# Exterior-product features moved from VectorE to GpSimd, with the loop's tile preparation issued one tile ahead

**Profile.** One profiled execution on the slowest core, in us unless ns is written; L12 is line 12 of the kernel. 1 busy time (PEld: TensorE's weight loads), 2 busy tenths in 40 slices (PEclk: granted clock), 3 DMA queues, 4 the chain that ended last, 5 costly groups with the idle time before them and its releaser, 6 DMA issues. The chain is left out here.

```text
span 4674.6 us, 49665 instructions; the slowest of 8 cores (4659.5 to 4674.6 us)
## 1 busy us (share of the span) xinstructions
PE 3353.5 (72%) x14468; PEld 1306.9 (28%) x14468; DVE 1288.0 (28%) x3254; ACT 947.8 (20%) x1940; POOL 95.1 (2%) x42
## 2 busy tenths in 40 slices
PE   3334432254785788488884889989897989898896
PEld 1112212111111111111112334434343434343342
DVE  2444344324214211511114112121211112122127
ACT  0000000031451555166650101101010101011010
POOL 0000000000000000000000000000000000000000
PEclk7666655555555555555555899999999999999998
DMA  3001012200000000000003451331405051515101
GB/s 61 28 27 28 31 46 64 65 1 16 5 1 16 5 1 1 21 1 1 1 5 36 49 50 26 34 42 16 60 1 57 19 50 26 50 25 50 26 7 66
DMA packets 215022, 129.87 MB, mean 28 GB/s; under 512 B 188640, under 2 KB 188640, under 8 KB 214768
## 3 DMA queue, kind: packets, MB, share of 16 engines
q0 software_dynamic: 200944, 76.35, 14.0%
q1 hardware_dynamic: 13824, 50.34, 3.4%
HBM read 192.51 MB, written 8.39 MB: 43 GB/s over the span
## 5 line engine op out<-in xcount | busy, mean ns | idle before, releaser
L768 PE MATMUL pD<-wd_sb,ht 128*128 128x512 bf16 x2816 | 638.1, 383 | 212.6 <-DVEq L780 204.1
L446 ACT ACTIVATE PT<-pS 128x512 bf16<-128x512 f32 (+3 forms) x1280 | 613.3, 531 | 365.2 <-PE pS L436 349.5
L467 PE MATMUL pAV<-PT,Vs 128*65 128x512 bf16 (+3 forms) x1280 | 624.7, 563 | 86.5 <-DVEq L456 41.1
L749 PE MATMUL pU<-xfT,wu_sb 128*128 128x512 bf16 x2816 | 666.9, 380 | 24.7 <-DMA wu_sb<-w_up 24.7
L739 PE MATMUL pG<-xfT,wg_sb 128*128 128x512 bf16 x2816 | 668.1, 380 | 1.0 <-DVEq L718 1.0
L755 ACT ACTIVATE sG<-pG 128x512 bf16<-128x512 f32 x352 | 210.3, 597 | 1750.6 <-PE pG L739 1750.6
L758 DVE TENSOR_TENSOR ht<-sG,pU 128x512 bf16<-128x512 bf16 x352 | 241.8, 687 | 1000.2 <-PE pU L749 1000.2
L768 PEld LDWEIGHTS pD<-wd_sb,ht 128*128 128x128 bf16 x2816 | 268.6, 98 | 582.1 <-issue 285.3
L749 PEld LDWEIGHTS pU<-xfT,wu_sb 128*128 128x128 bf16 x2816 | 275.8, 98 | 358.6 <-issue 27.3
L739 PEld LDWEIGHTS pG<-xfT,wg_sb 128*128 128x128 bf16 x2816 | 276.1, 98 | 335.5 <-issue 5.1
L436 PE MATMUL pS<-LQT,JLKT 6*128 6x512 bf16 (+3 forms) x1280 | 357.6, 537 | 4.9 <-ACT PT L446 2.7
(11 more groups left out here) (110 smaller groups left out, 1382.3 us busy)
## 6 DMA issues: line engine op xcount, KB each, us to landing
wg_sb<-w_gate POOLq DMA_DIRECT2D x8, 2816.0 KB, 25.0
wu_sb<-w_up POOLq DMA_DIRECT2D x8, 2816.0 KB, 24.3
wd_sb<-w_down POOLq DMA_DIRECT2D x8, 2816.0 KB, 18.1
xa<-x_kv SPq DMA_DIRECT2D x32, 512.0 KB, 3.7
xa<-xq SPq DMA_DIRECT2D x16, 512.0 KB, 3.7
xa<-xq_prev SPq DMA_DIRECT2D x16, 512.0 KB, 3.7
xqr<-xq SPq DMA_DIRECT2D x16, 512.0 KB, 3.8
out_q<-outst SPq DMA_DIRECT2D x16, 512.0 KB, 2.6
```

The lines of the kernel that those rows point to most:

```text
L446: P.emit("scalar", lambda s, sb=sb, off=off, pslot=pslot, ncols=ncols: s.activation(PT[pslot][:, 0:ncols], pS[sb][:, off:512], AF.Exp, bia ...
L467: return te.matmul(pAV[hb][:, off:512], Vs[:, kc, h, :], PT[pslot][:, 0:ncols], start=(kc == 0), stop=(kc == K - 1))
L749: ins = te.matmul(pU[gi][:], wu_sb[:, hc * 8 + dc, :], xfT[:, dc, tc * 512:(tc + 1) * 512], start=(dc == 0), stop=(dc == 7))
L768: ins = te.matmul(pD[:, nb * 512:(nb + 1) * 512], ht_sb[:, hc, t * 128:(t + 1) * 128], wd_sb[:, hc, nb * 512:(nb + 1) * 512], start=(hc == ...
```

**Old kernel.**

| what | value |
|---|---|
| time, median of 2 runs | 4677.86 us (4677.02 to 4678.71) |
| time of the profiled execution | 4676.16 us |
| its span, slowest core | 4674.6 us |
| PE busy, whole span | 3353.5 us (72%) |
| DVE busy, whole span | 1288.0 us (28%) |
| POOL busy, whole span | 95.1 us (2%), x42 instructions |
| window 100 to 400 us: PE, DVE, POOL busy | 123.39, 122.06, 0.00 us |
| window 800 to 900 us: PE, DVE, POOL busy | 27.52, 47.39, 0.00 us |

**Computes.**

```python
def exterior(p1, p2):                      # PAIRS = (0,1)(0,2)(0,3)(1,2)(1,3)(2,3)
    parts = [p1[..., i] * p2[..., j] - p1[..., j] * p2[..., i] for i, j in _PAIRS]
    L = jnp.stack(parts, axis=-1)
    n = jnp.maximum(jnp.linalg.norm(L, axis=-1, keepdims=True), 1e-12)
    return L / n
B, T, D = x.shape                          # 4, 4096, 1024; H = 16 heads
L_q = exterior((x_bigram @ W1_q).reshape(B, T, H, 4), (x_bigram @ W2_q).reshape(B, T, H, 4))
L_k = exterior((x @ W1_k).reshape(B, T, H, 4), (x @ W2_k).reshape(B, T, H, 4))
JL_k = L_k @ _J6.T
attn = softmax(causal(einsum('bqhc,bkhc->bhqk', L_q, JL_k) * 6.0 ** -0.5))
v = (x @ W_v + b_v).reshape(B, T, H, 64)
x = layernorm(x + einsum('bhqk,bkhd->bqhd', attn, v).reshape(B, T, D) @ W_o + b_o)
x = layernorm(x + moe(x))                  # 8 experts, top 2, hidden size 1408
```

**Change tried.**

`ext_front` and `ext_back` run on GpSimd instead of VectorE, except the copy of the features out of PSUM (`kk_sb`, now two buffers) before them and the copy of the transposes behind them. The reduction over the six squares becomes five additions. In both loops the `tile_prep` of the next tile is emitted ahead of the matmuls of the present one; the matmuls wait for `xt` at the count that stands when they are emitted.

```diff
-                    P.emit("vector", lambda v: v.tensor_copy(kk_sb[:], pv_t[:, off0:off0 + 128]),
-                           waits=[("mmv", P.val("mmv"))])
-                    P.emit("vector", lambda v: v.drain())
+                    P.emit("vector", lambda v, lb=lb: v.tensor_copy(kk_sb[lb][:], pv_t[:, off0:off0 + 128]),
+                           waits=[("mmv", P.val("mmv")), ("ss", se - 1)])
+                    P.emit("vector", lambda v: v.drain(), inc="kk")
+                    first = [("kk", P.val("kk"))]
                     for c, (i, j) in enumerate(PAIRS):
-                        P.emit("vector", lambda v, i=i, j=j: v.tensor_mul(
...
+                        P.emit("gpsimd", lambda g, i=i, j=j, lb=lb: g.tensor_mul(
+                            prodA[:], kk_sb[lb][:, o1 + i: o1 + 64: 4], kk_sb[lb][:, o2 + j: o2 + 64: 4]),
+                            waits=(first if c == 0 else ()))
+                        P.emit("gpsimd", lambda g, i=i, j=j, lb=lb: g.tensor_mul(
+                            prodB[:], kk_sb[lb][:, o1 + j: o1 + 64: 4], kk_sb[lb][:, o2 + i: o2 + 64: 4]))
+                        P.emit("gpsimd", lambda g: g.drain())
+                        P.emit("gpsimd", lambda g, c=c, lb=lb: g.tensor_tensor(
+                            Lraw[lb][:, :, c], prodA[:], prodB[:], ALU.subtract))
+                        P.emit("gpsimd", lambda g: g.drain())
+                    P.emit("gpsimd", lambda g, lb=lb: g.tensor_tensor(Lsq[:], Lraw[lb][:], Lraw[lb][:], ALU.mult),
                            waits=[("rr", P.val("rr"))])
-                    P.emit("vector", lambda v: v.reduce_sum(ssb[:], Lsq[:], axis=AX.X))
-                    P.emit("vector", lambda v: v.drain())
-                    P.emit("vector", lambda v: v.tensor_scalar_max(ssb[:], ssb[:], 1e-24))
-                    P.emit("vector", lambda v: v.drain(), inc="ss")
+                    P.emit("gpsimd", lambda g: g.drain())
+                    P.emit("gpsimd", lambda g, lb=lb: g.tensor_add(prodA[:], Lsq[:, :, 0], Lsq[:, :, 1]))
+                    P.emit("gpsimd", lambda g: g.drain())
...
+                    P.emit("gpsimd", lambda g: g.tensor_add(prodA[:], prodB[:], Lsq[:, :, 5]))
+                    P.emit("gpsimd", lambda g: g.drain())
+                    P.emit("gpsimd", lambda g: g.tensor_scalar_max(ssb[:], prodA[:], 1e-24))
+                    P.emit("gpsimd", lambda g: g.drain(), inc="ss")
...
                 def ext_back(se):
-                    P.emit("vector", lambda v, lb=lb: v.tensor_scalar_mul(nrnrm[:], rnrm[lb][:], -1.0),
+                    P.emit("gpsimd", lambda g, lb=lb: g.tensor_scalar_mul(nrnrm[:], rnrm[lb][:], -1.0),
                            waits=[("rr", se + 1), ("tk", P.val("tk"))])
...
-                            P.emit("vector", lambda v, c=c, lb=lb: v.tensor_tensor(
+                            P.emit("gpsimd", lambda g, c=c, lb=lb: g.tensor_tensor(
                                 Lsc[:, :, c], Lraw[lb][:, :, c], rnrm[lb][:], ALU.mult))
-                    P.emit("vector", lambda v: v.drain(), inc="lk")
+                    P.emit("gpsimd", lambda g: g.drain(), inc="lk")
                     head_transposes(dest, col0)
...
-                for kt in range(NKT):
-                    tile_prep(kt, x_kv, kt * 128, xT, kt % 2, [("mmv", kt - 1)])
+                tile_prep(0, x_kv, 0, xT, 0, [("mmv", -1)])
+                for kt in range(NKT):
+                    if kt + 1 < NKT:
+                        tile_prep(kt + 1, x_kv, (kt + 1) * 128, xT, (kt + 1) % 2,
+                                  [("mmv", kt)])
+                    emit_vmm(kt)
+                    ext_front(pV[kt % 2], 1024, True, JLKT, kt * 128)
                     if kt >= 1:
                         ext_back(kt - 1)
...
-                for s_ in range([NSLOT, 0][int(_SKIP_Q)]):
-                    i0 = NKT + 2 * s_
-                    tile_prep(i0, xq_h, s_ * 128, xT, s_ % 2, [("mmv", NKT + s_ - 1)])
-                    tile_prep(i0 + 1, xqp_h, s_ * 128, xTP, s_ % 2, [("mmv", NKT + s_ - 1)])
+                tile_prep(NKT, xq_h, 0, xT, 0, [("mmv", NKT - 1)])
+                tile_prep(NKT + 1, xqp_h, 0, xTP, 0, [("mmv", NKT - 1)])
+                for s_ in range(NSLOT):
+                    if s_ + 1 < NSLOT:
+                        i0 = NKT + 2 * (s_ + 1)
+                        tile_prep(i0, xq_h, (s_ + 1) * 128, xT, (s_ + 1) % 2, [("mmv", NKT + s_)])
+                        tile_prep(i0 + 1, xqp_h, (s_ + 1) * 128, xTP, (s_ + 1) % 2, [("mmv", NKT + s_)])
+                    emit_qmm(s_)
+                    ext_front(pV[s_ % 2], 0, False, LQT, s_ * 128)
                     ext_back(NKT + s_ - 1)
```

More of the change, by code:

```diff
@@ L157, in build_program @@
                 Lsc = sbA("Lsc", [128, H, C6], BF16)
-                kk_sb = sbA("kk_sb", [128, 128], F32)
+                kk_sb0 = sbA("kk_sb0", [128, 128], F32)
+                kk_sb1 = sbA("kk_sb1", [128, 128], F32)
                 zb = sbA("zb", [128, 128], BF16)
@@ L220, in build_program @@
                 rnrm = [rnrm0, rnrm1]
+                kk_sb = [kk_sb0, kk_sb1]
                 ext_state = {}
@@ L231, in ext_front @@
                     o1, o2 = 0, 64
+                    first = [("kk", P.val("kk"))]
                     for c, (i, j) in enumerate(PAIRS):
-                        P.emit("vector", lambda v, i=i, j=j: v.tensor_mul(
-                            prodA[:], kk_sb[:, o1 + i: o1 + 64: 4], kk_sb[:, o2 + j: o2 + 64: 4]))
-                        P.emit("vector", lambda v, i=i, j=j: v.tensor_mul(
-                            prodB[:], kk_sb[:, o1 + j: o1 + 64: 4], kk_sb[:, o2 + i: o2 + 64: 4]))
-                        P.emit("vector", lambda v: v.drain())
@@ L239, in ext_front @@
+                        P.emit("gpsimd", lambda g: g.drain())
+                        P.emit("gpsimd", lambda g, c=c, lb=lb: g.tensor_tensor(
                             Lraw[lb][:, :, c], prodA[:], prodB[:], ALU.subtract))
-                        P.emit("vector", lambda v: v.drain())
-                    P.emit("vector", lambda v, lb=lb: v.tensor_tensor(Lsq[:], Lraw[lb][:], Lraw[lb][:], ALU.mult),
+                        P.emit("gpsimd", lambda g: g.drain())
+                    P.emit("gpsimd", lambda g, lb=lb: g.tensor_tensor(Lsq[:], Lraw[lb][:], Lraw[lb][:], ALU.mult),
@@ new lines, in ext_front @@
+                    P.emit("gpsimd", lambda g: g.drain())
+                    P.emit("gpsimd", lambda g: g.tensor_add(prodB[:], prodA[:], Lsq[:, :, 2]))
+                    P.emit("gpsimd", lambda g: g.drain())
+                    P.emit("gpsimd", lambda g: g.tensor_add(prodA[:], prodB[:], Lsq[:, :, 3]))
+                    P.emit("gpsimd", lambda g: g.drain())
+                    P.emit("gpsimd", lambda g: g.tensor_add(prodB[:], prodA[:], Lsq[:, :, 4]))
+                    P.emit("gpsimd", lambda g: g.drain())
@@ L263, in ext_back @@
                             m = rnrm[lb] if JSIGN[oc] > 0 else nrnrm
-                            P.emit("vector", lambda v, c=c, oc=oc, m=m, lb=lb: v.tensor_tensor(
+                            P.emit("gpsimd", lambda g, c=c, oc=oc, m=m, lb=lb: g.tensor_tensor(
                                 Lsc[:, :, oc], Lraw[lb][:, :, c], m[:], ALU.mult))
                         else:
-                            P.emit("vector", lambda v, c=c, lb=lb: v.tensor_tensor(
+                            P.emit("gpsimd", lambda g, c=c, lb=lb: g.tensor_tensor(
                                 Lsc[:, :, c], Lraw[lb][:, :, c], rnrm[lb][:], ALU.mult))
-                    P.emit("vector", lambda v: v.drain(), inc="lk")
+                    P.emit("gpsimd", lambda g: g.drain(), inc="lk")
                     head_transposes(dest, col0)
@@ L284, in head_transposes, with emit_vmm @@
                     P.emit("vector", lambda v: v.drain(), inc="jl")
-                for kt in range(NKT):
-                    tile_prep(kt, x_kv, kt * 128, xT, kt % 2, [("mmv", kt - 1)])
+                def emit_vmm(kt):
                     b = kt % 2
@@ L301, in build_program @@
                     P.emit("vector", lambda v: v.drain())
-                    ext_front(pV[b], 1024, True, JLKT, kt * 128)
+                tile_prep(0, x_kv, 0, xT, 0, [("mmv", -1)])
[5 more added lines that the diff above has]
+                    ext_front(pV[kt % 2], 1024, True, JLKT, kt * 128)
                     if kt >= 1:
@@ L306, in build_program, with emit_qmm @@
                 P.emit("vector", lambda v: v.drain(), inc="jl")
-                for s_ in range([NSLOT, 0][int(_SKIP_Q)]):
-                    i0 = NKT + 2 * s_
-                    tile_prep(i0, xq_h, s_ * 128, xT, s_ % 2, [("mmv", NKT + s_ - 1)])
-                    tile_prep(i0 + 1, xqp_h, s_ * 128, xTP, s_ % 2, [("mmv", NKT + s_ - 1)])
+                def emit_qmm(s_):
                     sb_ = s_ % 2
@@ L322, in build_program @@
                            waits=[("xt", P.val("xt")), ("ss", NKT + s_ - 1), ("wA", W_SETUP)], inc="mmv")
```

(3 more changed lines are left out.)

**Estimate beforehand.** The prediction took the first stage's unoverlapped tile chain, with GpSimd replacing VectorE, as the bound: 4678 us plus 48 times 4.9 us (235 us), later stages unchanged, gave 4913 us, range 4765 to 5120.

**Outcome.** Change in run time: +4.8%.

The kernel after takes 1.0476 times as long as the kernel before (95% interval 1.046 to 1.0493). In some executions of every kernel some cores have a lower TensorE clock and take longer, for which the forecast has no term; the medians over all executions (5020.03 us after, 4806.85 us before) include them, and the times compared here are of executions without them, called undisturbed. These lie between 4898.89 and 4901.59 us, with 4900.32 us in the middle, against 4674.65 to 4678.82 us before: about 222 us more. The profiled execution took 4929.42 us on its slowest core, core 1.

A forecast was written before the change was run, and what follows sets the result against it.

The forecast's parts named there:

- the price of the chains: Exterior work per tile: GpSimd 32 instructions at about 0.35 us, 11.2 us, against VectorE's 6.35 us; 4.9 us more, 235 us over 48.
- TensorE's matmuls: V and key matmuls of each tile in the first stage: the sum held no term for a change in their busy time.
- The change does not break this chain: First stage: a tile stays one chain without overlap, GpSimd's part replacing VectorE's one for one, 48 times.
- Every difference in GpSimd's speed reaches the end: First stage, 48 tiles: any difference in speed of GpSimd's chain against VectorE's shows in the kernel's time.
- The early preparation hides nothing: Next tile's cast, transposes and copy (3.2 us) stay unhidden, since matmuls wait for an xt count including the next tile's copy.
- The lower bound: Exterior work at VectorE's speed with four more dependent additions, 0.23 us each: about 1 us a tile, 48 us in all.
- Cycles an element: GpSimd arithmetic: the skill's about 2.6 cycles an element for a two-input operation against 1 on VectorE, not yet shown by runs.

**Why the prediction was right in its mechanism, and which terms of its sum were off.**

**The main cause.** The exterior work of a tile took 6.14 us as a chain on VectorE and 10.73 us on GpSimd, and in both kernels nothing else of the stage runs beside it. TensorE's wait for its result grew from 357.1 to 574.7 us, 217.6 us over 48 tiles, and the kernel by about 222 us, from about 4678 to 4900.3 us (ratio 1.0476, interval 1.046 to 1.0493). With the work put back on VectorE, and the rest of the change kept, the kernel took 4680.1 to 4682.4 us beside 4679.5 to 4680.5 us of the kernel before: the move, with the five additions that replaced one reduction, is the whole loss.

**The step that failed: the size of two terms of the sum.** The forecast of 4913 us was 4678 us plus 48 times the difference of the two chains, and nothing else. The first term off is the price of the chains. An instruction of GpSimd with its drain was put at 0.35 us and the chain at 11.2 us, an estimate without a row of GpSimd arithmetic behind it; measured were 10.73 us over 32 instructions, 0.34 us each. VectorE's chain was taken as 6.35 us, from a tile with a chance gap of 0.29 us in it; a tile without such a gap has 6.14. So 4.59 us a tile were added where 4.85 had been forecast, 220 us and not 235 over 48 tiles. The second is TensorE's matmuls, whose change was put at nothing without a reason: the V and key matmuls were busy for 196.4 us before and 208.7 us after, 12.3 us more, at a mean granted clock that fell in the key tiles (100 to 450 us) from 0.65 to 0.58. About 7 us of shorter waits of TensorE were left out too. The errors lie on both sides and cancel in part: that 4913 came within 13 us of 4900.3 is partly luck.

**"The change does not break this chain": right.** The prediction read this from the order of the lists: GpSimd does the back of a tile (scaling the products) behind the front of the next (forming them), VectorE must copy the transposes that follow that back before it may cast new rows, and TensorE has those transposes ahead of its matmuls. The trace shows each engine idle while another works: 11.47 us of VectorE, 12.59 us of TensorE, 13.61 us of GpSimd in one tile of 23.90 us. The test of it: with the back emitted ahead of the front, and not one GpSimd instruction fewer, the kernel took 4488 us, 412 us less than the change and 4.1% less than the kernel before (4680 us; ratio 0.9541, interval 0.9423 to 0.9659). A key tile then took 13.31 us. GpSimd's price still counted there, since 11.83 of the 13.31 us were its chain, but cast, row transposes and matmuls now ran beside it. So the change was a loss because of the position and the price together, and the position was worth more. Whether the same order of emission would help with the work on VectorE was not run.

**"Every difference in GpSimd's speed reaches the end": right.** With the five additions done twice, 89 us by their rows, TensorE waited 89.3 us longer for GpSimd. The kernel itself took 80 us more, in one execution, with the V and key matmuls 10 us shorter.

**"The early preparation hides nothing": right to within a few us for the change as made.** The prediction gave as the reason that the matmuls wait for a count which includes the next tile's copy. That is only a part. With the wait set to the tile's own count the kernel took 4810.35 to 4812.54 us, 89 us less than the change and still more than before (ratio 1.0253, interval 1.0156 to 1.0351). Cast, row transposes and their copy are 3.2 us in a key tile, which would all be saved if the preparation ran hidden. Only the copy came out of the chain, about 1.2 us a tile or 57 us; another 25 us came from the matmuls, which were busy for less time. What kept the rest in the chain is the order of the lists again.

**The lower bound, VectorE's speed and 1 us a tile for four more additions, held but lay far below.** The five additions took 1.85 us where one reduction took 0.33, 1.52 us more a tile (73 us in all). The 18 products and differences took 5.80 us against 3.78, 2.02 us more a tile (97 us in all), and the scaling 0.69 us more (33 us). Two thirds of the loss are thus GpSimd's speed at the same instructions.

**Cycles an element.** The Trainium skill (GPSIMD Engine Reference, section 3.1) puts a two-input operation at 2.6 cycles an element on GpSimd against 1 on VectorE. At 16 elements the trace shows a much smaller distance, 0.246 us against 0.178 for the second product. Most of such an instruction is not its elements: the squares, with six times as many, took 0.346 us on GpSimd and 0.258 us on VectorE.

**What to carry to other kernels.**

Before work is moved to an idle engine, follow the program order of all lists through one turn of the loop and ask what could run beside it; if each engine waits for the next in a ring, the move changes only the price, and a small instruction with a drain cost more on GpSimd (0.38 us from product to difference, against 0.26 on VectorE). Where the work is split into a front and a back of different tiles, try the back of the older tile ahead of the front of the newer one; here it was worth 412 us. A prefetch is only one if the consumer's wait counts its own tile, and if what is prefetched stands neither behind the slow chain nor in front of the consumer on its engine.

**What the runs showed of the hardware that was not expected.**

- GpSimd is held up by VectorE's casts. In the kernel with the back ahead of the front, a GpSimd product on `kk_sb` that started at 303.13 us, inside VectorE's cast from SBUF to SBUF (303.01 to 303.72), took 0.69 us in place of 0.24 and ended at 303.82, 0.1 us behind the cast; the cast itself took 0.71 us in place of 0.69. The Trainium skill (SBUF — State Buffer, section Who interferes with whom) says that such a copy or cast in a two-port mode, if it issued first, locks GpSimd out until it ends; the trace agrees, though it doesn't show the mode of the cast. VectorE's copy of the transposes out of PSUM (0.69 us from 305.20) left the products beside it at 0.24 us. In the change as made the two engines ran together only in the first tile, and there one product beside the cast took 0.68 us.
- The same 768 V and key matmuls were busy for very different times, and no run shows why: 183.5 us with the wait set to the tile's own count, 192.6 with the work back on VectorE, 193.2 with the back ahead of the front, 196.4 before, 198.4 with the additions done twice and 208.7 in the change. The mean granted clock between 100 and 450 us, in the key tiles of all of them, was 0.66, 0.67, 0.73, 0.65, 0.61 and 0.58 in the same order, each a mixture of the levels of 1.2 and 2.4 GHz. The gap of 1.25 us ahead of the block is missing in the fastest alone, but it is there at 0.67 and at 0.58 alike; and the longest idle time, with the additions done twice, goes with 0.61 and not with the lowest value.
